# Row tables laid out by partition, one-hots compared against PSUM, and batch sums taken by ScalarE in a four-part graph network

**Profile.** One profiled execution on the slowest core, in us unless ns is written; L12 is line 12 of the kernel. 1 busy time (PEld: TensorE's weight loads), 2 busy tenths in 40 slices (PEclk: granted clock), 3 DMA queues, 4 the chain that ended last, 5 costly groups with the idle time before them and its releaser, 6 DMA issues. The chain is left out here.

```text
span 10052.4 us, 135109 instructions
## 1 busy us (share of the span) xinstructions
PE 4880.9 (49%) x31837; PEld 3623.4 (36%) x31837; DVE 6149.7 (61%) x8926; ACT 2426.8 (24%) x8084; POOL 5637.1 (56%) x5492
## 2 busy tenths in 40 slices
PE   0555605875521288658856885688422244330000
PEld 0441103542210277447735773577212244210000
DVE  6548976877744488758876886688645466330011
ACT  0000002432210266335533552455100000000000
POOL 0777875547657655135603550455037676777777
PEclk9555555555655599889988998899655566555555
DMA  1660003448953444374437444644573355332222
GB/s 48 81 81 10 1 4 81 106 95 110 110 84 81 96 127 124 91 217 124 125 97 211 124 126 120 185 124 120 110 120 61 65 111 110 66 63 39 39 39 39
DMA packets 1516653, 944.78 MB, mean 94 GB/s; under 512 B 1136572, under 2 KB 1261336, under 8 KB 1515982
## 3 DMA queue, kind: packets, MB, share of 16 engines
q1 hardware_dynamic: 541266, 492.57, 17.5%
q0 software_dynamic: 175616, 187.21, 14.3%
q10 hardware_dynamic: 799680, 264.02, 11.1%
HBM read 673.69 MB, written 268.04 MB: 94 GB/s over the span
## 5 line engine op out<-in xcount | busy, mean ns | idle before, releaser
L133 POOL DMA_INDIRECT pne_z<-msg_table,pne_index x1176 | 1175.8, 1000 | 1752.9 <-DMA pne_index<-src_slots 1418.3
L1823 PE MATMUL pne_psH<-pne_w_agg,pne_agg 64*128 64x192 f32 x18816 | 1641.1, 329 | 336.7 <-ACT pne_agg L1874 236.7
L1823 PEld LDWEIGHTS pne_psH<-pne_w_agg,pne_agg 64*128 64x128 f32 x18816 | 1545.6, 189 | 536.8 <-issue 407.0
L1862 ACT ACTIVATE pne_scaled<-pne_psH,slot_scal 128x64 f32<-128x64 f32 x4704 | 1022.4, 395 | 79.3 <-PE pne_psH L1823 79.3
L133 POOL DMA_INDIRECT hid_raw<-x,hid_index x392 | 400.6, 1022 | 546.3 <-DMA hid_index<-src_slots 420.3
L133 POOL DMA_INDIRECT deg_got<-att_src,deg_index x392 | 599.9, 1530 | 144.8 <-issue 123.1
L133 POOL DMA_INDIRECT att_got<-pay_rows,att_index x392 | 387.9, 990 | 375.9 <-DMA att_index<-edge_of 239.6
L2653 DVE TENSOR_TENSOR fin_y<-fin_got,fin_dis_s 128x512 f32<-128x512 f32 x49 | 33.9, 692 | 909.4 <-DMA fin_x<-x,fin_slots 909.4
L133 POOL DMA_INDIRECT atn_got<-att_scan,atn_index x392 | 416.7, 1063 | 248.6 <-issue 130.4
L133 POOL DMA_INDIRECT ate_got<-att_table,ate_index x392 | 379.9, 969 | 302.8 <-DMA ate_index<-ate_rows 183.1
L133 POOL DMA_INDIRECT pne_z<-msg_nodes,pne_index x392 | 387.9, 990 | 286.2 <-DMA pne_index<-src_rows 174.9
(11 more groups left out here) (557 smaller groups left out, 12418.1 us busy)
## 6 DMA issues: line engine op xcount, KB each, us to landing
pne_line<-lines SPq DMA_DIRECT2D x784, 128.0 KB
pne_hT<-hT SPq DMA_DIRECT2D x392, 256.0 KB
pne_mask<-mask_dst SPq DMA_DIRECT2D x392, 192.0 KB
mix_hT<-hT SPq DMA_DIRECT2D x112, 448.0 KB, 3.4
pno_hT<-hT SPq DMA_DIRECT2D x84, 448.0 KB, 5.0
hT<-pno_hn ACTq DMA_DIRECT2D x84, 448.0 KB, 5.8
msg_table<-pno_msg_rows ACTq DMA_DIRECT2D x168, 224.0 KB, 5.0
att_scan<-ate_out ACTq DMA_DIRECT2D x98, 280.0 KB, 3.4
```

The lines of the kernel that those rows point to most:

```text
L133: return pool.indirect_dma_start(out=out, out_offset=None, in_=table, in_offset=bass.IndirectOffsetOnAxis(ap=index, axis=0))
L1823: last = nc.tensor.matmul(psH[:, s, g, j, 0:W], agg[half, t.h, a, cols], w_agg[half, a, :], start=(a == 0), stop=(a == AGGS - 1))
L1862: last = S.activation(scaled[:, s, n, j, g, :], psH[:, s, g, j, c * D:(c + 1) * D], ACT.Copy, scale=scal[:, q, g, col])
```

**Starting point.**

| what | value |
|---|---|
| median of 3 runs | 10046.05 us |
| the profiled execution's own time | 10054.14 us |
| its span | 10052.4 us |
| TensorE busy | 4880.9 us (49%) |
| VectorE busy | 6149.7 us (61%) |
| ScalarE busy | 2426.8 us (24%) |
| GpSimd busy | 5637.1 us (56%), 5492 instructions |
| DMA packets | 1516653, of them 1136572 under 512 B; 944.78 MB, mean 94 GB/s |

**Computes.**

```python
# layer 0: attention over 2 heads, segments by src
h = (x @ W_lin + b_lin).reshape(N, 2, 64); ee = (edge_attr @ W_edge + b_edge).reshape(-1, 2, 64)
x_j = h[dst] + ee; alpha = leaky_relu((h[src] * att_i).sum(-1) + (x_j * att_j).sum(-1), 0.2)
e = exp(alpha - segment_max(alpha, src)[src]); alpha = e / (segment_sum(e, src)[src] + 1e-16)
out = segment_sum(x_j * alpha, src).mean(heads) + bias

# layer 1: four PNA layers
def _batchnorm(x, gamma, beta):
    mu = jnp.mean(x, axis=0); var = jnp.mean(jnp.square(x - mu), axis=0)
    return (x - mu) * jax.lax.rsqrt(var + 1e-5) * gamma + beta
for i in range(4):
    msg = concat([h[src], h[dst]]) @ WM + bM
    agg = concat([mean, max, min, std, var, sum of msg by dst])
    hu = (concat([h, agg, agg * amp, agg * att]) @ WU + bU) / sqrt(n)      # amp, att from log(deg + 1)
    hm = leaky_relu(_batchnorm(hu, g_t, b_t) @ Wmix + bmix, 0.01)
    h = relu(_batchnorm(hm + h, g_o, b_o)) + h

# layer 2: relu(spmm(x) @ W1), then spmm(h) @ W2, with self loops and degree scaling
# layer 3: a weighted sum over edges of (x @ weight)[neighbour], plus bias
```

**Modification.** Three things are changed. First, in the tables that pass between stages, a row of tile q of half g and partition p moves to place 392 p + 2 q + g, so that one partition's rows lie together; stores and loads are split by pairs instead of by halves, and the indices are turned into the new places by a few VectorE instructions (`LaneRow.place`). The table of one attention score and the output keep the old order. Second, the iota that the one-hots of the degree stage are compared with is copied to PSUM once and read from there. In attention over edges two mask loads are issued one step later in SyncE's program. Third, `bn_stats` and `bn_aggr` go: in the edge stage ScalarE sums U as it writes it and squares it in a second instruction with a sum; in the mix VectorE sums U as it writes it and ScalarE squares it; the final reduction is one `tensor_reduce`.

```diff
+def lane_rows(table, q, n=WPAIRS):
+
+    return table.rearrange("(p q g) d -> p q g d", g=2, p=P)[:, bass.ds(q, n), :, :]
+
+
+class LaneRow:
+
+
+
+    def __init__(self, sb, parts, size):
+        self.whole, self.high = sb("row_whole", [parts, size], I32), sb("row_high", [parts, size], I32)
+        self.low, self.other = sb("row_low", [parts, size]), sb("row_other", [parts, size])
+
+    def place(self, V, link, row):
+
+        link(V.tensor_copy(self.whole[:], row))
+        link(V.tensor_scalar(self.high[:], self.whole[:], 7, None, ALU.logical_shift_right))
+        link(V.tensor_scalar(self.whole[:], self.whole[:], P - 1, None, ALU.bitwise_and))
+        link(V.tensor_copy(row, self.high[:]))
+        link(V.tensor_copy(self.low[:], self.whole[:]))
+        link(V.tensor_scalar(self.other[:], row, float(HALF), float(TILES - 1), ALU.is_ge, ALU.mult))
+        link(V.scalar_tensor_tensor(row, row, 2.0, self.other[:], ALU.mult, ALU.subtract))
+        link(V.scalar_tensor_tensor(row, self.low[:], float(TILES), row, ALU.mult, ALU.add))
...
-        with nc.sbuf_tensor("U", [P, COLS], F32) as U, nc.sbuf_tensor("stats", [P, 2 * DSTEPS, 6], F32) as stats, \
-                nc.sbuf_tensor("stats_first", [P, 6], F32) as first, nc.sbuf_tensor("stats_rest", [P, 6], F32) as rest:
-            mem["U"], mem["stats"], mem["first"], mem["rest"] = U, stats, first, rest
+        with nc.sbuf_tensor("U", [P, COLS], F32) as U, nc.sbuf_tensor("moment_sums", [P, 2, CELLS], F32) as moment_sums:
+            mem["U"], mem["moment_sums"] = U, moment_sums
             for layer in range(LAYERS):
...
+                lane_row.place(V, link, src_f[:])
...
+                lane_row.place(V, link, slot[:])
                 link(V.tensor_copy(rows[:, :, 5].bitcast(I32), slot[:]))
                 link(V.tensor_scalar(slot[:], key[0][:], SHIFT, None, ALU.add))
+                lane_row.place(V, link, slot[:])
                 link(V.tensor_copy(rows[:, :, PAYW - 1].bitcast(I32), slot[:]))
                 V.sem_inc(ready, 1)
...
+        steps = pb("steps", [P, 512])
...
+                link(V.tensor_copy(steps[:, 0:TILES], iota[:]))
...
-                        V.tensor_tensor(hot_low[:, b], iota[:, 0:P].unsqueeze(1).unsqueeze(1).broadcast_to([P, 2, HOTB, P]),
+                        V.tensor_tensor(hot_low[:, b], steps[:, 0:P].unsqueeze(1).unsqueeze(1).broadcast_to([P, 2, HOTB, P]),
                                         low[:, :, tiles].unsqueeze(3).broadcast_to([P, 2, HOTB, P]), ALU.is_equal).then_inc(low_made, 1)
                         for n in range(2):
-                            V.tensor_tensor(hot_high[:, b, n], iota[:].unsqueeze(1).broadcast_to([P, HOTB, TILES]),
+                            V.tensor_tensor(hot_high[:, b, n], steps[:, 0:TILES].unsqueeze(1).broadcast_to([P, HOTB, TILES]),
                                             high[:, n, tiles].unsqueeze(2).broadcast_to([P, HOTB, TILES]), ALU.is_equal).then_inc(hot, 1)
                 dve.wait_ge(counted, 1)
...
+                lane_row.place(V, link, lo[:])
                 link(V.tensor_copy(node_of[:], by_pair(lo[:])))
                 V.sem_inc(sems("deg_mapped"), 1)
 
                 link(V.tensor_tensor(hi[:], end_slot[:], where[:, 1, :], ALU.add))
+                lane_row.place(V, link, hi[:])
...
-                    for g in range(2):
-                        sp.dma_start(x[:, t.h, :, g, :], node_rows(io["x"], g, t.s * WPAIRS)).then_inc(x_in[t.h], 16)
+                    load_rows(sp, x[:, t.h], io["x"], t.s * WPAIRS, x_in[t.h])
...
-                ring_pipeline(sp, [(0, load_index), (0, load_neg), (2, load_keep)], WSTEPS, peel=4)
+                ring_pipeline(sp, [(0, load_index), (1, load_neg), (3, load_keep)], WSTEPS, peel=4)
...
-def store_rows(act, table, rows, q, sem, pairs=WPAIRS):
+def store_nodes(act, table, rows, q, sem, pairs=WPAIRS):
 
     for g in range(2):
         act.dma_start(node_rows(table, g, q, pairs), rows.rearrange("p (k g) c -> p k g c", g=2)[:, :, g, :]).then_inc(sem, 16)
+
+
+def two_parts(pairs):
+
+    return ((0, (pairs + 1) // 2), ((pairs + 1) // 2, pairs // 2))
+
+
+def store_rows(act, table, rows, q, sem, pairs=WPAIRS):
+
+    for k, n in two_parts(pairs):
+        act.dma_start(lane_rows(table, q + k, n), rows.rearrange("p (k g) c -> p k g c", g=2)[:, k:k + n, :, :]).then_inc(sem, 16)
+
+
+def load_rows(sp, rows, table, q, sem, pairs=WPAIRS):
+
+    for k, n in two_parts(pairs):
+        sp.dma_start(rows[:, k:k + n, :, :], lane_rows(table, q + k, n)).then_inc(sem, 16)
 
 
...
+        squared_u, moments = sb("squared_u", [P, EB]), mem["moment_sums"]
...
-                    S.activation(U[:, bass.ds(t.s * EB, EB)], psU[:], ACT.Identity, bias=bU[:]).then_inc(n_("u_kept"), 1)
+                    if isinstance(t.i, int) and t.at == 0:
+                        S.activation(U[:, 0:EB], psU[:], ACT.Identity, bias=bU[:]).then_inc(n_("u_kept"), 1)
+                        act.wait_ge(n_("u_kept"), t.n() + 1)
+                        count_first(nc, act, n_("counted"), rep * (steps + 3), U, squared_u, moments, EB)
+                        return
+                    cell, block = bass.ds(t.s, 1), U[:, bass.ds(t.s * EB, EB)]
+                    S.activation(block, psU[:], ACT.Identity, bias=bU[:], accum_out=moments[:, 0, cell]).then_inc(n_("u_kept"), 1)
+                    act.wait_ge(n_("u_kept"), t.n() + 1)
+                    act.wait_ge(n_("counted"), rep * 3 + t.n() + 2)
+                    S.activation(squared_u[:], block, ACT.Square, accum_out=moments[:, 1, cell]).then_inc(n_("counted"), 1)
                 lag = 1 if by_node else 0
-                pipe(act, None, ([(0, pair, 0)] if by_node else []) +
+                pipeline(act, None, ([(0, pair, 0)] if by_node else []) +
                      [(lag, square, 0), (lag + 2, lambda t, link: scale(t, link, 1), 0), (lag + 1, deviate, 0), (lag, square_mean, 0),
-                      (lag + 1, lambda t, link: scale(t, link, 0), 0), (lag + 3, keep_u, 0)])
+                      (lag + 1, lambda t, link: scale(t, link, 0), 0), (lag + 3, keep_u, 0)], rep, steps, peel=6)
...
-                first = Link(dve, n_("first"), rep * 9)
+                first = Link(dve, n_("first"), rep * 10)
                 first(V.memset(tiny[:], 1e-30))
+                first(V.memset(moments[:].rearrange("p m c -> p (m c)"), 0.0))
...
-                def count(t, link):
-                    dve.wait_ge(n_("u_kept"), t.n() + 1)
-                    if isinstance(t.i, int) and t.at == 0:
-                        link(V.bn_stats(mem["first"][:], U[:, PAD:EB]))
-                        V.bn_stats(mem["rest"][D:P, :], U[D:P, 0:PAD]).then_inc(n_("counted"), 1)
-                        dve.wait_ge(n_("counted"), rep + 1)
-                    else:
-                        link(V.bn_stats(mem["stats"][:, bass.ds(t.s, 1), :].rearrange("p o c -> p (o c)"), U[:, bass.ds(t.s * EB, EB)]))
-
...
-                                           (1, lambda t, link: combine(t, link, 0), 2), (4, count, 1)], rep, steps, peel=6)
+                                           (1, lambda t, link: combine(t, link, 0), 2)], rep, steps, peel=6)
...
+def count_first(nc, act, counted, done, U, squares, moments, size):
+
+
+
+    for rows, cols, cell in ((slice(0, P), slice(PAD, size), 0), (slice(D, P), slice(0, PAD), CELLS - 1)):
+        for n, func in enumerate((ACT.Identity, ACT.Square)):
+            nc.scalar.activation(squares[rows, cols], U[rows, cols], func, accum_out=moments[rows, n, cell:cell + 1]).then_inc(counted, 1)
+            done += 1
+            act.wait_ge(counted, done)
...
-    size = EB if name == "mix" else DM
-    blocks = COLS // size - 1
-    stats, start, rest = mem["stats"], mem["first"], mem["rest"]
-    counts = (blocks * size, size - PAD, PAD)
-    mv, raw, part = sb("mv", [P, 3, 2]), sb("raw", [P, 2]), sb("part", [P, 3, 2])
+    moments = mem["moment_sums"]
+    blocks = WSTEPS if name == "mix" else DSTEPS
+    raw = sb("raw", [P, 2])
...
-            link = Link(dve, sems(name + "_link"), rep * 27)
+            link = Link(dve, sems(name + "_link"), rep * 11)
             link(V.memset(eps[:], EPS))
-            link(V.memset(mv[:].rearrange("p n c -> p (n c)"), 0.0))
-            passed(dve, sems)
-            link.put(V.bn_aggr(mv[:, 0, :], stats[:, 1:1 + blocks, :]))
-            link.put(V.bn_aggr(mv[:, 1, :], start[:].unsqueeze(1)))
-            link(V.bn_aggr(mv[D:P, 2, :], rest[D:P, :].unsqueeze(1)))
-
-            for n, size_n in enumerate(counts):
-                m, r = mv[:, n, :], part[:, n, :]
-                link(V.tensor_tensor(r[:, 1:2], m[:, 0:1], m[:, 0:1], ALU.mult))
-                link(V.tensor_tensor(r[:, 1:2], r[:, 1:2], m[:, 1:2], ALU.add))
-                link(V.tensor_scalar(r[:, 1:2], r[:, 1:2], float(size_n), None, ALU.mult))
-                link(V.tensor_scalar(r[:, 0:1], m[:, 0:1], float(size_n), None, ALU.mult))
```

(51 more changed lines are left out.)

**Estimate beforehand.** The kernel was taken as a row of stages with different limits, priced one by one. Savings of 35, 70, 75, 100, 35, 20, 95, 80 and 20 make 530 us, less about 10 of index arithmetic: 9530 us (9330 to 9760).

**After the run.** Change in run time: -4.9%.

The changed kernel takes 9558.6 us (median of 4 runs, 9553.1 to 9566.1) beside 10047.3 us before: ratio 0.9512, 95% interval 0.9495 to 0.9528, so 489 us fewer. The table gives the length of each stage, worked out from the two traces as the time from its first gather (or its first ScalarE or VectorE instruction in the mix, the layer outputs and the last output) to that of the next stage. "To slots" is the stage that gathers the rows of nodes into the order of slots.

What follows compares the result with a forecast made beforehand.

Steps and rivals of the forecast that it cites:

- Degree stage: One-hots with the iota in PSUM: gathers at about 1.25 us, one-hots unchanged, VectorE then ends the stage; 35 us saved.
- Attention over nodes and the last output: Runs of 1 to 2 KB where DMA is nearly full: 1.4 us off 49 steps, 2.7 off 28; 70 and 75 us.
- The gather-bound stages: Stages running at the gathers' pace, 0.95 us plus 0.3 us issue: only the wait for the index shrinks, about 100 us.
- Layer outputs: The three layer outputs, from the new row order: 35 us saved.
- Mix: Two counts leave VectorE in a 3.6 us step, ScalarE has room: 112 steps times 0.85 us, 95 us saved.
- Final sums: Shorter final sums of the batch statistics: 20 us saved.
- Edge stage: About 1.0 us off VectorE, limited by a TensorE and ScalarE loop of about 13.1 us: 0.4 us a step, 80 us.
- Later mask loads: The later mask load gives 20 us.
- The fear of slower gathers: Rows 100 KB apart make some 5,500 gathers 0.1 us longer (550 us); with edge-stage loss about 10260 us; slower given 0.04.

**Why the prediction was right in its total, and where its terms were not.**

The kernel was forecast at 9530 us (9330 to 9760) and took 9558.6 us. The 489 us saved have three main causes. The batch statistics taken off VectorE give 250 us: with them alone the kernel takes 9802.0 us beside 10051.5. Row tables written in runs of several rows give about 165 us net. No kernel had this part alone; the figure is worked out from the stages (79 of attention over nodes, 75 of the last output, 12, 13 and 9 of the layer outputs, the attention tables and the convolutions, less 11 and 7 of index arithmetic and 4 in the move to slots). That the size of the piece is what pays is shown: with the rows at their new places but moved one by one the kernel takes 9823.3 us, 265 us more. The one-hots compared against PSUM give 60 us when they stand alone (9991.0 us), 54 of them in their own stage. The rest, 18 us, is the later mask loads, from a single run. The parts nearly add up, 250 + 165 + 60 + 18 = 493 us, since they lie in different stages.

- **Degree stage, 35 us forecast, 47 measured.** The mechanism was as argued, and stronger. While VectorE compared two operands out of SBUF, gathers took 1.94 us each; with one operand in PSUM they take 0.94 us, where 1.25 was forecast, and the comparisons stay at 1.78 us. Before, VectorE waited 53.1 us for ScalarE, which stood behind the last gathers; now 0.7 us. With the one-hots alone changed the stage is 54 us shorter, and 7 us of index arithmetic come back in the changed kernel. The stage then ends with VectorE's chain: the last gather starts at 1282 us, no gather is seen from 1290 to 1480 us, and VectorE is busy for 175.6 of these 190 us. The Trainium skill, SBUF — State Buffer, section "Who interferes with whom", states that a VectorE instruction with two SBUF inputs contends with a GpSimd instruction that reads SBUF, and one with at most one such input, outside the 2-port modes, does not; the traces agree with that rule.
- **Attention over nodes and the last output, 70 and 75 us forecast, 79 and 75 measured.** Here the step held, and the cause was narrower than forecast. With the rows at their new places but each stored and loaded alone, the two stages take 722.8 and 229.4 us, more than before the change; with only the loads so divided they take 574.9 and 146.6 us. So it takes the stores in runs, of rows of 260 and 292 bytes. The savings of 1.4 and 2.7 us a step were put down as estimates without a working (1.6 and 2.7 came), so how near they came is no test of a cost model. One of the rates that they leaned on was misread: the last output moved 186 GB/s before, and not 152.
- **The gather-bound stages, 100 us forecast, about 20 measured.** This step failed. The argument was that a lighter DMA load would shorten the wait for the index. There was hardly such a wait. Eight gathers of 0.95 us with 0.3 us of issue fill the step; before the change the gaps between the gathers of a stage came to 137 us in the attention tables and to 119 to 130 us for each 392 gathers in the move to slots, the convolutions, the sum by src and the last nodes, of which the issue is nearly all. Attention tables gained 13 us, 9 of them in those gaps, and the first convolution 9, in which the mean of a gather fell from 1022 to 999 ns; the move to slots lost 4, and the second convolution, the sum by src and the last nodes stayed within 1 us each.
- **Layer outputs, 35 us forecast, 12 measured.** Mis-sized. The DMA engines were full before, with 256-byte rows, at 343 GB/s (40279 of 46124 packets under 512 B in 90 us), and are full after at 352 GB/s (1453 of 13117). With single rows at the new places the three outputs take 380.7 us, and 377.0 before the change. That the bytes were the limit there is an inference from these rates. The Trainium skill, DMA: Bandwidth & Descriptors, section "Specifications", asks for at least 512 bytes for line rate, and says that below it the engine reads, modifies and writes. The attention over nodes agrees in kind; by the rule alone the layer outputs should have gained much too, and they gained 3% in bandwidth, so the measurement decides.
- **Mix, 95 us forecast, 149 measured.** Mis-sized, and the step misread: it was given as 3.6 us and is 3.96 us in the mean. It fell to 2.76 us, by 1.20 us and not by 0.85, nearly all of the 1.24 us that the two counts took on VectorE. The 27 distances between the 28 steps of a layer give 32 us, in four layers 130. ScalarE's 0.99 us of bias, 0.95 us of square and 0.19 us of accumulator read fit beside VectorE's two instructions of 1.09 us. The other 19 us are the final sum and the shorter end of each mix.
- **Final sums, 20 us forecast, about 31 measured.** From the first aggregation to the last sum VectorE took 4.4 us before (4145.59 to 4149.98 us), now 0.45 us (4006.08 to 4006.53): 3.9 us, eight times. They are part of the 149 us of the mix and of the 101 us of the edge stage.
- **Edge stage, 80 us forecast, 101 measured, some 16 of them final sums.** The argument was that VectorE's saving of 1 us a step would be cut short by a loop over TensorE and ScalarE in which the new square stands. Such a loop is there: it takes 13.0 us with hardly a gap, and with the same square moved out of it the kernel takes 9482.3 us, 76 us less. But its length was argued wrongly. The forecast led it through both halves of TensorE's product and put it at 13.1 us before the square; its own terms (two times 4.17, 2.7 and 1.5) add up to 12.5, and 13.1 us with a square on top would have made the step longer than its 13.5 us, and not 0.4 us shorter. In the trace the path through both halves takes about 12.5 us (an estimate: 8.1 until the second half ends, 0.2 until ScalarE takes it up, 4.2 from there to the next product). The longer path, 13.0 us, leads through the first half alone and then through ScalarE's write of U, the square, both accumulator reads and the square of z. The 0.4 us a step are thus partly luck: layers 1 to 3 gained 0.6 us a step (13.84 to 13.26 in the mean), layer 0 none (13.65 to 13.71; its 3 us in all come from its end). There ScalarE also copies the gathered rows inside the loop (0.60 and 0.20 us), and with the square moved 44 us came at once.
- **Later mask loads, 20 us forecast, 18 measured** in one run of the kernel with them put back.
- **The fear of slower gathers** from rows 100 KB apart did not come true: the mean of a gather is 0.94 to 1.06 us in every stage, as it was before outside the degree stage.

That the total came so near is in part luck, as the misses cancel: 80 us too much in the gather-bound stages, 23 in the layer outputs and 2 in the mask loads, against 12 too little in the degree stage, 9 in the attention over nodes and 55 in the statistics (mix, edge stage and final sums: 195 forecast, 250 measured).

**What to carry to other kernels.**

When work is moved from the busiest engine to an idle one, look where in the idle engine's order it is put: here the same 0.7 us of ScalarE a step were worth 76 us in all, depending on whether they stood before or after the instruction that TensorE waits for. Larger pieces paid in the stages whose DMA engines were busy at a low rate (108 and 186 GB/s, rows of 260 and 292 bytes stored one by one); they brought next to nothing where the engines already moved 343 GB/s, or where the gathers and their issue fill the step. Price each stage by what fills its step, and do not spread a gain over stages in which the wait it shortens was hardly there.

**What the runs showed of the hardware that was not expected.**

- Stores of single rows of 260 and 292 bytes, each with a gap to the next one from the same partition, are slower than stores of the same rows when neighbouring partitions write neighbouring rows: in the attention over nodes the stores' queue took 38.7% of the 16 engines' time against 21.9%, for 15.85 against 17.53 MB in the same 400 us, and the stage took 722.8 instead of 654.3 us. Why is open; no run here separates the distance between partitions from the gaps.
- Small stores also lengthen the gathers' own transfers. Of two kernels that differ only in the stores, both with single-row loads, the one that stores single rows spends 47.3% of the engines' time in the gathers' queue for 16.12 MB, and the one that stores runs 32.6% for 20.81 MB. The kernel before, whose stores took less of the engines' time, spent 58.6% for 18.24 MB, so the store queue's share is not the measure of it; the mechanism is open.
- A ScalarE instruction with a sum is followed by a read of the accumulator of 0.29 us (the write of U, source in PSUM) or 0.19 us (the square, source in SBUF), VectorE's by one of 0.08 us. The two on ScalarE differ in function too, and no run separates that from the source.
